# Four weight pieces of 512 columns, loaded in pairs: two issues of 24,576 B for each partition in place of four of 12,288 B

### Which function is being tuned?

```python
flat_y = pad(relu(conv(x, Wff, P))).reshape(B, -1)      # 32 x 10368
flat_x = x.reshape(B, -1)                               # 32 x 8192
def step(fy, _):
    r = flat_x - fy @ W_exp.T
    e = sqrt(sum(r * r))
    grad = -(r / e) @ W_exp
    return (fy - LR * grad, e)                          # five times
return x_in + opt(fy) + conv(x, Wbyp, 0)
```

### What does the change do?

Pieces 0 and 1 are loaded by one issue, and so are pieces 2 and 3. The host lays each pair out so that a partition's part is one run of 24,576 B (6 x 512 x 2 float32). SBUF holds what it held before. A slab has four semaphores in place of six: chunk 0 waits for the first pair, chunk 4 for the second, chunks 8 and 9 for the small pieces, as before. At the start of a pass, pieces 0 and 1 of the pass's second slab go out at `main_done` as before; piece 2, which went out at `last_done`, now goes with piece 3 behind `g_moved`. The end slab is paired the same way.

```diff
+LOADS = 4
+LOAD_OF = [0, 0, 1, 1, 2, 3]
...
-        landed = [[sem(f"landed{b}_{n}") for n in range(PIECES)] for b in range(BUFS)]
+        landed = [[sem(f"landed{b}_{n}") for n in range(LOADS)] for b in range(BUFS)]
...
+        def load_of(b, n, xs=XS):
+
+            return slab[b][:, xs * STARTS[LOAD_OF.index(n)]:xs * (STARTS + [QUARTER])[LOAD_OF.index(n) + LOAD_OF.count(n)]]
...
-            def load_piece(s, b, n):
-                source = w_pieces[s, n] if n < 4 else (w_left, w_right)[n - 4][s]
-                nc.sync.dma_start(piece_of(b, n), source).then_inc(landed[b][n], 16)
+            def load(s, b, n):
+                source = w_pairs[s, n] if n < 2 else (w_left, w_right)[n - 2][s]
+                nc.sync.dma_start(load_of(b, n), source).then_inc(landed[b][n], 16)
...
                 sp.wait_ge(main_done, S - 1)
-                for n in range(4):
-                    load_piece(s, b, n)
+                for n in range(2):
+                    load(s, b, n)
                 sp.wait_ge(last_done, S - 1)
-                for n in range(4, PIECES):
-                    load_piece(s, b, n)
+                for n in range(2, LOADS):
+                    load(s, b, n)
...
                     sp.wait_ge(main_done, first)
-                    for n in range(2):
-                        load_piece(1, 1 - b, n)
+                    load(1, 1 - b, 0)
                     sp.wait_ge(last_done, first)
-                    load_piece(1, 1 - b, 2)
                     sp.wait_ge(g_moved, 2 * p)
-                    for n in range(3, PIECES):
-                        load_piece(1, 1 - b, n)
+                    for n in range(1, LOADS):
+                        load(1, 1 - b, n)
...
-                if STARTS[piece] == CHUNK_AT[n] * Q:
-                    dve.wait_ge(landed[b][piece], loads * 16)
+                if n in (0, 4, 8, 9):
+                    dve.wait_ge(landed[b][LOAD_OF[piece]], loads * 16)
...
-        main = rows[..., :4 * BANK].reshape(slabs, QUADS, Q, xs, 4, BANK).transpose(0, 4, 1, 2, 3, 5)
-        return (np.ascontiguousarray(main.reshape(slabs, 4, P, xs * BANK)),
+        main = rows[..., :4 * BANK].reshape(slabs, QUADS, Q, xs, 2, 2, BANK).transpose(0, 4, 1, 2, 5, 3, 6)
+        return (np.ascontiguousarray(main.reshape(slabs, 2, P, 2 * xs * BANK)),
```

More of the change, by code:

```diff
@@ L58, with build @@
 CH_Q = C // QUADS
-def build(nc, x_in, wff_in, wbyp_in, w_pieces, w_left, w_right, end_pieces, end_left, end_right, out):
+def build(nc, x_in, wff_in, wbyp_in, w_pairs, w_left, w_right, end_pairs, end_left, end_right, out):
     xn_dram = nc.dram_tensor("xn_scratch", (XROWS, XCOLS), F32, kind="Internal").ap()
@@ L198, in _ @@
         def _(sp):
-            def load_piece(s, b, n):
-                source = w_pieces[s, n] if n < 4 else (w_left, w_right)[n - 4][s]
-                nc.sync.dma_start(piece_of(b, n), source).then_inc(landed[b][n], 16)
+            def load(s, b, n):
+                source = w_pairs[s, n] if n < 2 else (w_left, w_right)[n - 2][s]
+                nc.sync.dma_start(load_of(b, n), source).then_inc(landed[b][n], 16)
             sp.dma_start(x_in_rows, x_in.rearrange("b (g c) h w -> (b g) (c h w)", g=GN_GROUPS)
                          .rearrange("(t p) c -> p t c", p=P)).then_inc(x_loaded, 16)
-            for n in range(PIECES):
-                load_piece(0, 0, n)
+            for n in range(LOADS):
+                load(0, 0, n)
             sp.wait_ge(f_ready, 6)
@@ L210, in _ @@
             sp.wait_ge(res_stored, 16 * QUADS)
-            for n in range(PIECES):
-                load_piece(1, 1, n)
+            for n in range(LOADS):
+                load(1, 1, n)
             def load_slab(s, S, b):
                 sp.wait_ge(main_done, S - 1)
-                for n in range(4):
-                    load_piece(s, b, n)
+                for n in range(2):
+                    load(s, b, n)
                 sp.wait_ge(last_done, S - 1)
-                for n in range(4, PIECES):
-                    load_piece(s, b, n)
+                for n in range(2, LOADS):
+                    load(s, b, n)
             for p in range(PASSES):
@@ L240, in _ @@
                 sp.wait_ge(last_done, first + SLABS - 1)
-                for n in range(PIECES):
-                    source = end_pieces[0, n] if n < 4 else (end_left, end_right)[n - 4][0]
-                    sp.dma_start(piece_of(b, n, END_XS), source).then_inc(landed[b][n], 16)
+                for n in range(LOADS):
+                    source = end_pairs[0, n] if n < 2 else (end_left, end_right)[n - 2][0]
+                    sp.dma_start(load_of(b, n, END_XS), source).then_inc(landed[b][n], 16)
             sp.wait_ge(main_done, PASSES * STEPS - 1)
@@ L643 @@
     w = np.asarray(L0_conv_W_exp)
-    w_pieces, w_left, w_right = by_quarter(w[:SLABS * ROWS], XS)
-    end_pieces, end_left, end_right = by_quarter(w[SLABS * ROWS:], END_XS)
+    w_pairs, w_left, w_right = by_quarter(w[:SLABS * ROWS], XS)
+    end_pairs, end_left, end_right = by_quarter(w[SLABS * ROWS:], END_XS)
     arrays = {
@@ L650 @@
         "wbyp": np.ascontiguousarray(np.transpose(L0_conv_Wbyp.reshape(C, C), (1, 0))),
-        "w_pieces": w_pieces,
+        "w_pairs": w_pairs,
         "w_left": w_left,
         "w_right": w_right,
-        "end_pieces": end_pieces,
+        "end_pairs": end_pairs,
         "end_left": end_left,
```

### Where does the old version spend its time?

How to read it: one execution, slowest core, us unless ns; L and a number is a source line. 1 busy time by engine, 2 the same in 40 slices (tenths; PEclk the granted TensorE clock), 3 DMA queues, 4 the chain that set the end, 5 groups by cost and what they waited for, 6 DMA issues and landing times.

```text
span 4200.5 us, 189388 instructions
## 1 busy us (share of the span) xinstructions
PE 3953.6 (94%) x87698; PEld 2532.0 (60%) x87698; DVE 3815.9 (91%) x2473; ACT 207.5 (5%) x656; POOL 6.4 (0%) x13
## 2 busy tenths in 40 slices
PE   3999999999999999899999998999999989999998
PEld 1666666656666666566666665666666656666665
DVE  4999999989999999899999998999999889999997
ACT  0000000000000000000000000000000000000000
POOL 0000000000000000000000000000000000000000
PEclk9999999999999999999999999999999999999999
DMA  8999999999999999899999998999999999999997
GB/s 261 413 422 422 423 422 423 422 380 418 423 423 423 422 423 420 362 422 423 423 423 422 423 406 361 421 422 423 422 423 422 402 382 422 423 423 422 423 422 300
DMA packets 204538, 1717.57 MB, mean 409 GB/s; under 512 B 24896, under 2 KB 37920, under 8 KB 93984
## 3 DMA queue, kind: packets, MB, share of 16 engines
q1 hardware_dynamic: 186672, 1701.92, 97.2%
q10 hardware_dynamic: 17776, 14.25, 1.4%
HBM read 1711.60 MB, written 4.47 MB: 409 GB/s over the span
## 4 chain that ended last, share of the span: by engine, by line
PE 47%; DMA 39%; DVE 10%; issue 3%; SPq 0%; ACT 0%; DVEq 0%; POOL 0%; ACTq 0%; POOLq 0%
DMA slab<-w_pieces 39%; PE bank L546 33%; PE bank L523 10%; DVE wT L387 9%; PE bank L558 3%; PE bank L534 1%; DVE fT L448 0%; SPq L201 0%; DVEq L383 0%; ACT y_sb L325 0%; PE bank L491 0%; PE bank L596 0%; DMA slab<-f_scratch 0%; DVE sT L408 0%; DVE slab L433 0%
## 5 line engine op out<-in xcount | busy, mean ns | idle before, releaser
L387 DVE STREAM_TRANSPOSE wT<-slab 128x1536 f32<-128x1536 f32 (+2 forms) x2150 | 3669.9, 1755 | 262.6 <-DMA slab<-w_pieces 254.0
L523 PE MATMUL bank<-wT,fT 128*32 128x192 f32 (+1 forms) x34830 | 1618.5, 327 | 132.5 <-DVE wT L387 83.7
L523 PEld LDWEIGHTS bank<-wT,fT 128*32 128x32 f32 x34830 | 1124.2, 110 | 622.9 <-DVE wT L387 212.9
L546 PE MATMUL bank<-slab,sT 32*32 32x512 f32 x40960 | 1417.4, 597 | 10.1 <-issue 7.2
L546 PEld LDWEIGHTS bank<-slab,sT 32*32 32x32 f32 x40960 | 756.8, 103 | 539.9 <-issue 272.4
L558 PE MATMUL bank<-slab,sT 64*64 64x288 f32 (+1 forms) x10240 | 670.9, 394 | 5.7 <-issue 5.6
L558 PEld LDWEIGHTS bank<-slab,sT 64*64 64x64 f32 x10240 | 461.0, 133 | 282.8 <-issue 185.0
L325 ACT ACTIVATE y_sb<-bank 128x192 f32<-128x192 f32 (+1 forms) x215 | 70.7, 329 | 3511.0 <-PE bank L523 3511.0
L534 PE MATMUL bank<-y_sb,fold_to 128*128 128x192 f32 (+1 forms) x860 | 196.3, 351 | 26.0 <-ACT y_sb L325 0.4
L534 PEld LDWEIGHTS bank<-y_sb,fold_to 128*128 128x128 f32 x860 | 133.3, 189 | 106.6 <-ACT y_sb L325 106.6
L408 DVE STREAM_TRANSPOSE sT<-bank 128x384 f32<-128x384 f32 (+1 forms) x215 | 117.7, 548 | 53.4 <-PE bank L534 53.1
(11 more groups left out here) (45 smaller groups left out, 54.0 us busy)
## 6 DMA issues: line engine op xcount, KB each, us to landing
slab<-w_pieces SPq DMA_DIRECT2D x840, 1536.0 KB, 13.1
slab<-w_left SPq DMA_DIRECT2D x210, 864.0 KB, 19.5
slab<-w_right SPq DMA_DIRECT2D x210, 768.0 KB, 20.9
slab<-end_pieces SPq DMA_DIRECT2D x20, 1024.0 KB, 8.2
x_rows<-xn_scratch ACTq DMA_DIRECT2D x210, 24.0 KB, 5.4
slab<-xn_scratch ACTq DMA_DIRECT2D x3, 1024.0 KB, 12.5
slab<-end_left SPq DMA_DIRECT2D x5, 576.0 KB, 12.9
slab<-end_right SPq DMA_DIRECT2D x5, 512.0 KB, 13.6
```

The lines of the kernel that those rows point to most:

```text
L387: nc.vector.transpose(to, of).then_inc(t_ready, 1)
L523: done = nc.tensor.matmul(y[k * B:(k + 1) * B], fT[:, block * B:(block + 1) * B], turned[:, i * rows:(i + 1) * rows], start=(0 < block < Q ...
L546: last = nc.tensor.matmul(g_bank[q][n * B:(n + 1) * B, :], sT[rows, at:at + B], piece_of(b, n, xs)[rows, x * BANK:(x + 1) * BANK], start=f ...
```

### What were the times without the change?

| | before |
|---|---|
| time, median of 3 runs | 4202.93 us (4201.97 to 4207.33) |
| profiled execution, its own time / its span | 4202.33 / 4200.5 us |
| TensorE matmul busy | 3953.6 us (94%) |
| VectorE busy | 3815.9 us (91%) |
| packets of SyncE's DMA queue: number, MB, share of 16 engines | 186,672, 1701.92 MB, 97.2% |
| granted TensorE clock, all slices | 9 tenths or more |
| chain that ended last, by engine | PE 47%, DMA 39%, VectorE 10% |

### Did it help?

The kernel now needs 5.2% more time.

The changed kernel takes 4417.85 us (median of 4 runs, 4415.57 to 4429.47) against 4202.86 us: a ratio of 1.0516, 95% interval 1.0503 to 1.0529. It is slower by 215 us, or 1.0 us for each of 215 slabs.

A forecast was written before the change was run, and what follows sets the result against it. The DMA rate was taken to bound the mid-pass loop. 4203 us plus 10 us of gaps between loads and 10 us at the pass ends gave 4223 us, range 4197 to 4295 us.

The forecast's parts named there:

- The transfer rate bounds the loop before: Mid-pass loop: one turn takes 18.94 us, and a slab of 7,776 KB at 423 GB/s needs 18.8 us.
- longer runs do not move faster: DMA transfers: the change leaves bytes and rate alone, and no row shows longer runs moving faster.
- From a landing to the next issue nothing changes: Mid-pass, from the first landing to the next slab's loads: 18.94 - 9.29 = 9.65 us, unchanged.
- A load's start and completion take about 1.7 us: DMA loads: taken from a small 81 KB transfer that lands after 1.9 us, 0.2 of it transfer.
- it fits by a hair: Mid-pass: about 1.8 us of backlog hides a load's start, 5.6 before; gaps of 0.05 us a slab, 10 us.
- The case of 0.4 us too little: Mid-pass: a start costs 0.4 us more than the remaining backlog, adding 84 us and giving 4297 us.
- The ends of the passes: Pass ends, queue dry: chunk 0 turned later, 1 to 3.7 us a pass, about 2 us x 5 = 10 us.

### Why was the prediction wrong?

The forecast was 4223 us with a range to 4295; measured were 4417.85 us. The direction was right, the size missed by a factor of eleven (20 us forecast, 215 measured).

The main cause is that the DMA queue runs dry once a slab, because the next loads go out too late for their size. Chunk 0, the first tenth of a slab that VectorE turns, may start only when 3,072 KB have landed. From that landing to the issue of the next loads it is 9.65 us of VectorE and TensorE work, and the next pair lands 9.98 us (median) after its issue. The loop takes 9.65 + 9.98 = 19.63 us, and 19.64 us is the median distance measured from one slab's first issue to the next one's, against 18.90 us before. The coarser landing by itself is enough for the loss: the kernel before, all loads short, with chunk 0 made to wait for piece 1 as well, took 4509.58 us. Pairing pieces 0 and 1 alone took 4427.21 us. And with all loads paired but chunk 0 halved, so that the loads go out 0.7 to 0.8 us earlier, 132 of the 215 us came back (4286.26 us).

Point by point:

- The transfer rate bounds the loop before, and longer runs do not move faster. This held as far as the traces go. While the queue is full the changed kernel moves 3,072 KB in 7.39 us (426 GB/s), against 423 GB/s before.
- From a landing to the next issue nothing changes, 9.65 us. Right in the slabs at full clock: 9.64 us after.
- A load's start and completion take about 1.7 us, and about 1.8 us of backlog are left to hide them, so it fits by a hair, for 0.05 us a slab. This is the step that failed. The 1.7 us came from stores of 81 KB, which the kernel issues before its first pass (1.9 us to landing). A pair of the changed kernel takes 9.98 us in mid-pass, of which 7.44 us are transfer at 423 GB/s, so its start, slow beginning and completion are 2.5 us together. The missing 2.5 - 1.8 = 0.7 us are paid in every slab (18.90 to 19.64 us). The case of 0.4 us too little, which the prediction also priced, ends at 4297 us.
- The prediction had no term for TensorE's clock. TensorE now waits 1.46 us (median) for chunk 0 where it waited 0.30, and in 13 of 200 distances from slab to slab (40 of each pass) the granted clock is at half behind that wait. There product 2, whose end releases the next loads, takes 7.4 to 9.0 us in place of 6.5, and the loop is longer.
- The ends of the passes cost 2 us each, 10 us in all. This was too little as well, and by the same step. The queue is dry there, and the first pair of a pass lands 10.8 to 11.0 us after its issue, where the prediction had 1.7 + 7.4 = 9.1 us. The transpose of the residual, which stands behind chunk 0 on VectorE, begins 12.5 to 12.7 us after that issue in place of 8.3 to 10.0 us. The slabs behind it are longer too.

The trace of the kernel before held a better row for the failed step. At the start of its second pass the queue is dry too (0 GB/s from 876 to 877 us), and its first piece of 1,536 KB is there 882.99 - 876.28 = 6.7 us after the issue, of which 3.7 us are transfer:

```profile
876.28 1.98 SPq L201 DMA_DIRECT2D slab<-w_pieces  x4
...
882.99 1.78 DVE L387 STREAM_TRANSPOSE wT<-slab 128x1536 f32<-128x1536 f32 x1 [4.42 <-DMA slab<-w_pieces]
```

That is 3.0 us beside the transfer, not 1.7, and more than the 1.8 us that were left.

The sum from the trace: between the first issues of the first and the last slab the changed kernel takes 211 us longer, of 213 us between the spans. The 175 distances from the eighth slab of each pass on grew from 18.98 to 19.76 us on average, which is 138 us. The other 39, at the starts and ends of the passes, grew by 73 us; at the median growth of 0.73 us they would have grown by 28, so the passes' starts cost some 45 us more than the loop, not 10. The clock's part lies within these sums: the 13 distances at half clock are 22.0 us on average where the other 187 are 19.8, 29 us, and 7 of the 13 lie in the third to seventh slab of a pass. The 29 us are at most what the clock costs, as a late landing may be part of it. That the clock, and not something beside it, makes them was not shown by a run: the attempt to keep TensorE busy in its wait, with six more small matmuls a step, took 5278.65 us, 861 us more than the change, and did not keep the clock up.

The second pair has a price of its own that the prediction did not see. Paired alone it cost 84 us (4286.68 us): VectorE takes its chunks in order, stands 0.6 to 2.5 us until the pair lands, and then pushes the rest of the slab, the residual and the next release back. In the changed kernel this loop lies under the slower first one: with only the first pair left as one load, the time is no shorter (4427.21 us).

The Trainium skill ("DMA: Bandwidth & Descriptors", section "Anatomy of one DMA — SWDGE (gpsimd) path") fits a transfer issued by GpSimd with about 2.0 us plus its bytes at 436 GB/s, and puts most of the 2 us behind the last byte. By that page a pair would take an estimated 9.2 us; the loads here, issued by SyncE, took 9.98 us, and the measurement decides. With 9.2 us the loop would be an estimated 18.85 us, and the change would have fitted.

The Trainium skill ("TensorE: Matmul & The Clock Gate", Part 1) lists two states of the clock, 1.2 GHz and 2.4 GHz, and a third for a die with three or more busy cores. This kernel runs on one core, and the 1 us stretches shown here agree, with 1.00 and 0.50 and a mixed value only where it changes.

### What carries over to other kernels?

Where the release of a buffer hangs on the landing of the first load into the other one, a larger load is not just fewer issues: add landing to next issue, the load's own transfer time, and the price of a load that meets a dry queue, and compare the sum with the time of all transfers of that round. Take that price from a load of a like size and direction (6.7 us for 1,536 KB at a pass start before the change, 9.98 us for 3,072 KB after it), not from a small store, and do it for every landing that an in-order engine waits for, since each closes a loop of its own and the slower one set the time here. If large loads are wanted, shorten the work between landing and release first: a smaller first chunk bought back 132 of 215 us.

### What did the runs show of the hardware?

- With the same bytes to wait for, one load of 24,576 B a partition did better than two of 12,288 B: 4417.85 against 4509.58 us. The second of the two goes out 0.52 us after the first. At full clock the distance of slabs is 19.81 against 19.98 us; the rest of the 92 us are distances at half clock, 13 against 51 of 200.
- TensorE's granted clock fell to half behind some of its waits for chunk 0. With a median wait of 0.30 us (the kernel before) it fell in none of 200 distances, with 1.46 us (the change) in 13, with 1.66 us (short loads, chunk 0 waiting for two) in 51. In the changed kernel the waits of the 13 were 1.57 to 3.30 us, and 34 others of 1.57 us or more kept the full clock.
- With twelve more matmuls in the body of TensorE's loop (six a step) the instruction queue moved 12.57 MB in place of 1.33, and TensorE's idle time in front of the fold for which the profile shows no wait came to 436 us.
- The order of the same 192 small matmuls matters: over all four pieces in turn they take 6.52 us, over two pieces and then the other two 9.87 us. Why was not tried.
